# Radial features in two blocks of 64 rows, and their products in pairs

**Profile.** How to read it: one execution, slowest core, us unless ns; L and a number is a source line. 1 busy time by engine, 2 the same in 40 slices (tenths; PEclk the granted TensorE clock), 3 DMA queues, 4 the chain that set the end, 5 groups by cost and what they waited for, 6 DMA issues and landing times. The chain is left out here.

```text
span 2719.3 us, 52666 instructions
## 1 busy us (share of the span) xinstructions
PE 2334.9 (86%) x13118; PEld 1673.9 (62%) x13118; DVE 2087.4 (77%) x6459; ACT 1679.2 (62%) x3410; POOL 1586.7 (58%) x1382
## 2 busy tenths in 40 slices
PE   0899898989898989898982899999599999999994
PEld 0566565656566656565651888888466666666663
DVE  1898898888988888889883888887267767667674
ACT  0787887788878878788770666667233433334332
POOL 3655555555555656565640566666466666666664
PEclk9999999999999999999995999999799999999997
DMA  5555555555555555555561667776455555555562
GB/s 165 164 172 165 158 173 160 165 157 170 162 162 162 169 155 169 156 171 160 164 131 48 186 218 228 230 232 211 140 144 167 167 161 180 163 173 173 165 179 68
DMA packets 278289, 451.71 MB, mean 166 GB/s; under 512 B 92050, under 2 KB 108120, under 8 KB 278018
## 3 DMA queue, kind: packets, MB, share of 16 engines
q1 hardware_dynamic: 200162, 311.98, 38.4%
q0 software_dynamic: 49280, 73.66, 11.2%
q10 hardware_dynamic: 28800, 65.55, 6.7%
HBM read 293.82 MB, written 171.76 MB: 171 GB/s over the span
## 5 line engine op out<-in xcount | busy, mean ns | idle before, releaser
L573 POOL TENSOR_TENSOR r<-q,half 128x4 f32<-128x4 f32 x100 | 102.3, 1023 | 367.9 <-DVE q L947 367.9
L547 POOL DMA_INDIRECT xg<-in_x,sidx x208 | 236.9, 1139 | 100.7 <-issue 61.5
L1166 POOL DMA_INDIRECT x<-x1d,tidx x200 | 224.9, 1125 | 90.8 <-issue 70.0
L1496 POOL DMA_INDIRECT out_rows<-od,tidx x200 | 236.3, 1181 | 66.1 <-issue 66.1
L547 POOL DMA_INDIRECT xg<-in_x,didx x208 | 222.5, 1070 | 56.8 <-issue 56.8
L1480 POOL DMA_INDIRECT xg<-x,sidx x208 | 206.4, 992 | 71.3 <-issue 62.2
L599 PE MATMUL banks<-r,w_sb 80*96 80x512 f32 (+1 forms) x500 | 240.4, 594 | 0.3 <-DVE p_s L813 0.3
L1590 ACT ACTIVATE agg<-banks 128x192 f32<-128x192 f32 x200 | 65.2, 326 | 253.4 <-PE banks L1562 253.4
L743 ACT ACTIVATE x1n<-xn,shift,r 128x160 f32<-128x160 f32 x400 | 175.4, 509 | 61.5 <-ACT outn L775 32.7
L1514 PE MATMUL banks<-hid,w_sb 128*128 128x512 f32 (+1 forms) x400 | 194.5, 599 | 1.2 <-DVE n_s L1626 0.8
L612 PE MATMUL banks<-id_sb,z 128*96 128x128 f32 (+1 forms) x600 | 92.8, 316 | 107.9 <-DVE h_sb L894 55.0
(11 more groups left out here) (235 smaller groups left out, 7462.0 us busy)
## 6 DMA issues: line engine op xcount, KB each, us to landing
ybc<-edge_rows SPq DMA_DIRECT2D x250, 192.0 KB, 5.1
ybc<-edge_rows SPq DMA_DIRECT2D x150, 256.0 KB, 4.1
xn<-in_x SPq DMA_DIRECT2D x100, 320.0 KB, 3.9
x<-x1n ACTq DMA_DIRECT2D x100, 320.0 KB, 3.6
out_rows<-outn ACTq DMA_DIRECT2D x100, 320.0 KB, 2.2
dline<-dst_line SPq DMA_DIRECT2D x100, 256.0 KB
self_rows<-selfo SPq DMA_DIRECT2D x50, 384.0 KB, 2.3
selfo<-self_rows SPq DMA_DIRECT2D x50, 384.0 KB, 3.5
```

Of the source, the lines that this page charges most:

```text
L547: pool.indirect_dma_start(out=xg[u][:, side * TG + t, :], out_offset=None, in_=x, in_offset=bass.IndirectOffsetOnAxis(ap=idx[:, t:t + 1], ...
L1166: pool.indirect_dma_start(out=x1, in_=x1d[u][:, t, :], in_offset=None, out_offset=bass.IndirectOffsetOnAxis(ap=tidx[u][:, t:t + 1], axis=0 ...
L1496: pool.indirect_dma_start(out=out, in_=od[u][:, t, :], in_offset=None, out_offset=bass.IndirectOffsetOnAxis(ap=tidx[u][:, t:t + 1], axis=0 ...
```

**Starting point.**

| what | before |
|---|---|
| median of 3 runs | 2730.42 us (2721.75 to 2731.03) |
| profiled execution, its span | 2721.1 us, 2719.3 us |
| TensorE matmul busy, whole span | 2334.9 us (86%) |
| TensorE busy in 400 to 700 us | 272.92 of 300 us |
| VectorE busy in 400 to 700 us | 264.29 us |
| ScalarE busy in 400 to 700 us | 240.16 us |
| share of the DMA engines in 400 to 700 us | 0.56 |
| granted TensorE clock in 400 to 700 us | 0.98 |

**Task.**

```python
w1 = rbf @ W_rbf
m1_s, m1_v = _cg_tp(msg_s, msg_v, y0, y1, w1[:, :CS], w1[:, CS:2*CS],
                    w1[:, 2*CS:2*CS+CV], w1[:, 2*CS+CV:2*CS+2*CV], w1[:, 2*CS+2*CV:])

def _cg_tp(s, v, y0, y1, w_ss, w_sv, w_vs, w_vv0, w_vv1):
    out_s = concat([w_ss * s * y0, w_vv0 * (v . y1) / sqrt(3)])
    out_v = concat([(w_sv * s) * y1, w_vs * v * y0, w_vv1 * cross(v, y1) / sqrt(2)])
```

**Modification.** The radial tile has 128 rows instead of 80: rows 0 to 63 hold the 16 radial numbers times (x, y, z) and one more edge row whose weights are zero, rows 64 to 127 times (1, y0, y1's first two), of which the first two have weights. Three products read the lower block and two the upper. They are issued as rbf_s with rbf_vv0, rbf_vs with rbf_vv1_next, and rbf_vv1_prev alone; the banks, the waits and the order of VectorE's products follow. The two loads of a group become four.

```diff
-    ("rbf_s", 80, 128), ("rbf_vv0", 80, 96), ("rbf_vs", 80, 96), ("rbf_vv1_next", 80, 96), ("rbf_vv1_prev", 80, 96),
+    ("rbf_s", 64, 128), ("rbf_vv0", 64, 96), ("rbf_vs", 64, 96), ("rbf_vv1_next", 64, 96), ("rbf_vv1_prev", 64, 96),
...
+HIGH = ("rbf_s", "rbf_vs")
...
-                rbf_rep, y_rep, r80 = two("rbf_rep", [80, GROUP]), two("y_rep", [80, GROUP]), two("r80", [80, GROUP])
+                rbf_rep, y_rep, rad = two("rbf_rep", [P, GROUP]), two("y_rep", [P, GROUP]), two("rad", [P, GROUP])
...
+                        for low, row in ((0, YX), (64, ONE)):
+                            sp.dma_start(rbf_rep[u][low:low + 64, :], edge_rows[RBF:RBF + 16, cols].unsqueeze(1).broadcast_to([16, 4, GROUP])
+                                         ).then_inc(rbf_in[u], 16)
+                            sp.dma_start(y_rep[u][low:low + 64, :], edge_rows[row:row + 4, cols].unsqueeze(0).broadcast_to([16, 4, GROUP])
+                                         ).then_inc(rbf_in[u], 16)
...
-                        job(i, u, 2, ["r_ready"], [(W("rbf_s"), r80[u][:])], "w_s")
+                        pe.wait_ge(s0["msgs_sb"], new(i, u))
+                        job(i, u, 2, ["r_ready"], [(W("rbf_s"), rad[u][64:128, :])], "w_s")
+                        job(i, u, 0, [], [(W("rbf_vv0"), rad[u][0:64, :])], "w_vv0")
 
                     def radial(i, u):
-                        job(i, u, 0, ["msgs_sb"], [(W("rbf_vs"), r80[u][:])], "w_vs")
-                        job(i, u, 1, ["msgv_sb"], [(W("rbf_vv1_next"), r80[u][:])], "w_next")
-                        job(i, u, 2, ["p_s"], [(W("rbf_vv1_prev"), r80[u][:])], "w_prev")
-
-                    def radial_dot(i, u):
-                        job(i, u, 0, ["p_vs"], [(W("rbf_vv0"), r80[u][:])], "w_vv0")
+                        pe.wait_ge(s0["msgv_sb"], new(i, u))
+                        job(i, u, 2, ["p_s"], [(W("rbf_vs"), rad[u][64:128, :])], "w_vs")
+                        job(i, u, 1, [], [(W("rbf_vv1_next"), rad[u][0:64, :])], "w_next")
+
+                    def radial_last(i, u):
+                        job(i, u, 0, ["p_vv0"], [(W("rbf_vv1_prev"), rad[u][0:64, :])], "w_prev")
 
                     def attend(i, u):
-                        job(i, u, 2, ["p_prev", "p_vv0"], [(W("av_s"), p_s[u][:]), (W("av_dotv"), p_vv0[u][:])], "av_ps")
+                        job(i, u, 2, ["p_vv0", "p_vs"], [(W("av_s"), p_s[u][:]), (W("av_dotv"), p_vv0[u][:])], "av_ps")
...
-                        job(i, u, 0, [], [(W("val_v_vs"), p_vs[u][:]), (W("val_v_next"), p_next[u][:]),
+                        job(i, u, 0, ["p_prev"], [(W("val_v_vs"), p_vs[u][:]), (W("val_v_next"), p_next[u][:]),
...
-                        product(i, u, msgv, "msgv_sb", 96, 0, "w_vs", p_vs, "p_vs", "valv_ps")
+                        product(i, u, msgv, "msgv_sb", 96, 0, "w_vv0", p_vv0, "p_vv0", "av_ps")
...
-                        product(i, u, msgv, "msgv_sb", 96, 2, "w_prev", p_prev, "p_prev", "valv_ps")
-                        product(i, u, msgv, "msgv_sb", 96, 0, "w_vv0", p_vv0, "p_vv0", "av_ps")
+                        product(i, u, msgv, "msgv_sb", 96, 2, "w_vs", p_vs, "p_vs", "valv_ps")
+                        product(i, u, msgv, "msgv_sb", 96, 0, "w_prev", p_prev, "p_prev", "valv_ps")
```

More of the change, by code:

```diff
@@ L210, in W @@
             c, r, n = COL[name]
-            return w_sb[0:rows or r, c:c + n]
+            low = 64 if name in HIGH else 0
+            return w_sb[low:low + (rows or r), c:c + n]
         def V(name, rows):
@@ L531, in _ @@
                         sp.wait_ge(idx_in[u], 32 * ITERS + 32)
-                        sp.wait_ge(rbf_in[u], 32 * ITERS + 32)
+                        sp.wait_ge(rbf_in[u], 64 * ITERS + 64)
                         sp.wait_ge(a_out[u], 16 * ITERS + 16)
@@ L689, in period @@
                         node(MESSAGE, node_product, 1)
-                        at(MESSAGE, radial_dot)
+                        at(MESSAGE, radial_last)
                         at(ATTEND, output)
@@ L717, in messages @@
                         evict(i, u, "msgs_ps", "p_s", msgs, 0, 128, "msgs_sb", ACT.Identity, bias=msg_bias[:, 0:1])
-                        evict(i, u, "msgv_ps", "p_vv0", msgv, 1, 96, "msgv_sb")
+                        evict(i, u, "msgv_ps", "p_vs", msgv, 1, 96, "msgv_sb")
                     def attended(i, u):
@@ L826, in norm_start @@
                         last.then_inc(s0["xc_ok"], 1)
-                        dve.wait_ge(rbf_in[u], 32 * i + 32)
-                        wait_old(dve, s0["w_vv0"], i, u)
-                        v.tensor_tensor(r80[u][:], rbf_rep[u][:], y_rep[u][:], ALU.mult).then_inc(s0["r_ready"], 1)
+                        dve.wait_ge(rbf_in[u], 64 * i + 64)
+                        wait_old(dve, s0["w_prev"], i, u)
+                        v.tensor_tensor(rad[u][:], rbf_rep[u][:], y_rep[u][:], ALU.mult).then_inc(s0["r_ready"], 1)
                     def norm_squares(i, u):
@@ L1694, in blk @@
         c, r, n = COL[name]
-        return a[:r, c:c + n]
+        low = 64 if name in HIGH else 0
+        return a[low:low + r, c:c + n]
     g0 = lambda n: np.asarray(w["L0_gnn_" + n])
@@ L1707, in pack_weights @@
     ss, sv, vs, vv0, vv1 = wr[:, 0:64], wr[:, 64:128], wr[:, 128:160], wr[:, 160:192], wr[:, 192:224]
-    blk("rbf_s")[1::5, 0::2] = ss
-    blk("rbf_s")[0::5, 1::2] = sv
+    blk("rbf_s")[1::4, 0::2] = ss
+    blk("rbf_s")[0::4, 1::2] = sv
     for c in range(3):
         nxt, prv = (c + 1) % 3, (c + 2) % 3
[L1712 to L1715, removed]
+        blk("rbf_vv0")[c::4, c::3] = vv0
+        blk("rbf_vs")[1::4, c::3] = vs
+        blk("rbf_vv1_next")[nxt::4, c::3] = vv1
+        blk("rbf_vv1_prev")[prv::4, c::3] = vv1
         blk("av_dotv")[c::3, 0:64] = g0("W_alpha")[64:]
```

**Estimate beforehand.** The prediction took the first stage to be bound by a chain across TensorE, ScalarE and VectorE, not by TensorE alone. +11 us and -10 us summed to near zero, giving 2728 us, range 2700 to 2750 us.

**Effect.** The edit cost 1.1% of the run time.

| | before | after |
|---|---|---|
| median | 2730.18 us (2721.75 to 2731.03, 4 runs) | 2759.63 us (2750.01 to 2762.07, 4 runs) |
| span of the profiled execution | 2719.3 us | 2760.3 us |
| mean granted TensorE clock over the span | 0.965 | 0.943 |
| TensorE busy, 400 to 700 us | 272.92 us | 271.97 us |

The change makes the kernel slower: the ratio is 1.0111, 95% interval 1.0093 to 1.0129.

A forecast was written before the change was run, and what follows sets the result against it.

The forecast's parts named there:

- a pair overlaps in one of its records only: First stage, TensorE: only one record of each product overlaps, so a pair takes 1.29 us instead of 1.72.
- A second product ahead of the gate product: Longer groups: rbf_vv0 ahead of the gate product adds 0.43 us to the chain, 25 times, +11 us.
- The shorter groups gain 0.4 us: Other kind of group: VectorE, which waited 0.41 us for rbf_vs, starts with the dot product's factor; 25 times, -10 us.
- The sum of these is near zero: First stage: +11 us and -10 us nearly cancel; with pairs that overlap wholly it would be -10 us.
- TensorE time saved after the gate product only lengthens its idle time at the next transposes: First kind of group: TensorE already idles 2.17 us for VectorE's h_sb; time saved after the gate product only lengthens that.
- The way to slower that was named: Float32 pairs do not overlap, gate product 0.86 us later, 25 times: 2747 us; slower by over 0.5% had chance 0.24.
- The wider loads and more DMA issues lie off the chain: Loads of a group: wider loads and two more DMA issues were claimed to lie off the chain.

**Why the prediction was wrong.**

The forecast was 2728 us, between 2700 and 2750 us, and 2759.63 us were measured. The main cause is TensorE's clock, which the prediction left out. Groups of 512 edges alternate between a longer and a shorter kind, and the change leaves the time of two groups at full clock alone (53.54 us against 53.48 us). But 12 stretches of 13.6 to 13.7 us at half clock come in, 5.2 us each, 62 us, and two short falls of 3 us together, for 15 stretches of 3.4 us that cost 25 us.

The stretches begin where TensorE has waited for Tv (ScalarE's copy of transposed node rows) and then runs the node products and the fifth radial product, which stands alone and uses 64 of the array's 128 rows. The change brought two things there: the wait grew from 0.40 to 1.38 us, and the product came down from 80 to 64 rows. The runs take them apart:

- The product's rows set how long the clock stays low. With the pairs, the order and the wait kept and only this product put on 128 rows, the clock fell at this place 17 times, each for 3.4 us and never for 13.7 us, and the kernel took 2718.19 us.
- The wait counts too. With one more half-row product put into it, it was 0.52 us in the groups that began at full clock, and none of the twelve from 400 to 1400 us had a long stretch, while five of the six that began with a short fall, and waited 1.09 us, had one (2739.74 us); with the first pair behind the gate product it was at most 0.67 us, and there was none (2684.96 us).
- The overlap is not needed: with the three lower-block products on 64 rows, the two others on 128, and nothing overlapped, there were eleven long stretches (2798.51 us). With all five on 128 rows and a wait of 1.25 us there was none (2744.41 us), which agrees, but its groups were too alike to weigh much.

Point by point:

- **Products start in order, so a pair overlaps in one of its records only and takes three, 1.29 us.** Wrong: both records of one product ran beside both of the other, and a pair took 1.06 us, where one product took 0.86 us. TensorE's gain is larger than forecast, and it did not help.
- **A second product ahead of the gate product (the one that ScalarE's gates wait for) makes the longer groups 0.43 us longer.** Right: measured were 0.41 us at the gate product (2.13 us from the start of the last message product to it, 1.72 us before) and 27.42 - 26.93 = 0.49 us in the group. Part is the second product, part a wait for ScalarE's msgs that the change puts ahead of the pair. Moving the pair behind the gate product took 1.34 us off these groups, so the chain was read rightly.
- **The shorter groups gain 0.4 us, since VectorE no longer waits for rbf_vs.** Right: 26.55 to 26.12 us.
- **The sum of these is near zero.** Right at full clock: 0.06 us per pair of groups.
- **TensorE time saved after the gate product only lengthens its idle time at the next transposes, and costs nothing there.** This step failed, twice. The freed time did not go to that idle time (it shrank, 2.39 to about 2.0 us in front of the longer groups, 2.15 to 1.78 us in front of the shorter); it widened another one, 0.40 to 1.38 us, at the wait for Tv. And the clock was put at nothing, without a reason, where 62 + 3 - 25 = 40 us were measured. In the kernel before the clock already fell behind idle times of 2.1 to 2.4 us, 15 times at about 1.7 us; its mean over 300 us, 0.98, hid that.
- **The way to slower that was named**, pairs that do not overlap (2747 us), was not what happened. Its price was about right: with the overlap taken away by putting all five products on 128 rows the kernel took 2744.41 us, less than the change.
- **The wider loads and more DMA issues lie off the chain.** Supported: the kernel that ended at 2684.96 us has them all.

**What to carry to other kernels.**

Before freeing TensorE time that is not on the binding chain, look where the idle time will open, and read the granted clock microsecond by microsecond, not as a mean: here 12 of the groups lost 5.2 us each behind a wait of 1.4 to 2.0 us. A product whose contraction is short may be cheaper at full height with zero weights, if it stands alone (2718.19 against 2759.63 us here); keep half-height products for where they overlap something. Issue new work behind the product that another engine's long chain waits for: the same pairs, one place later, gave 1.5% where they had cost 1.1%.

**What the runs showed of the hardware.**

- How long the granted clock stayed low depended on the rows of the array in use, not only on whether TensorE was busy: 12 of 12 falls at the lone fifth product lasted 13.6 to 13.7 us with 64 rows, and 17 of 17 lasted 3.4 us with 128. In the stretches at 0.50 TensorE was busy without a gap (13.60 of 13.60 us) and the clock stayed low; what ran there was the lone 64-row product, then products of 64 to 96 columns, then two of 512 columns, near whose end the clock was back. The Trainium skill, "TensorE: Matmul & The Clock Gate", Part 1, says that the gate passes the array's clock at full or at half, by how busy TensorE has been. The trace agrees on the two levels (1.00 and 0.50); being busy alone did not bring the clock back in those 13.60 us.
- The clock fell behind idle times of TensorE of 1.38 us (ten of twenty groups in the change) and of 2.1 to 2.4 us (15 times in the kernel before).
- In the first stage nearly all stretches at 0.50 lasted either 3.4 us or 13.6 to 13.7 us.
- Float32 products on different halves of the array overlap though each is two records: 1.06 us for a pair against 0.86 us for one. Part of the extra 0.2 us may be a cost of going from full to half height: two products that did not overlap took 2.08 us with one on 128 and one on 64 rows, 1.82 us with both on 128. No run tested this by itself.
- How the wait and the rows add up to a fall stays open: with the lone product on 128 rows, two of seven waits of 1.37 or 1.38 us and all fifteen of 1.94 or 1.95 us still brought a short fall, while 22 waits of 1.23 to 1.26 us with all five products on 128 rows brought none at this place; and 1.09 us with half rows brought eleven long ones in the kernel without overlap.
